# A three-stage transformer layer: softmax inverses read back from DRAM in the final stage, new order tables in the local stage

## The edit

**Local stage.** The order tables of all engines are new, and a second set of tables (`SP_LAST`, `PE_LAST`, ...) orders the last chunk. GpSimd's and VectorE's products are placed 1.0 slots ahead instead of 0.5. The skewed copy of the attention weights through DRAM (store, wait for it, load) is two steps of SyncE, so that other steps can stand between store and load. The mean of each layer norm: VectorE adds the two channel halves, and TensorE does one matmul in place of two.

```diff
-LEAD = 0.5
+LEAD = 1.0
-    (11.78, "skew", 0), (13.2, "skew", 1), (14.72, "fold_load", 28),
+    (-14.214, "fold_load", 28), (-13.932, "skew_out", 0),
+    (-13.838, "skew_in", 0), (-13.599, "fold_load", 29), (-12.532, "skew_out", 1), (-11.405, "skew_out", 2),
-    (-13.53, "fold", 0), (-12.84, "fold", 1), (-12.14, "h_mean", 0), (-10.65, "fold", 2),
+    (-54.243, "fold", 12), (-30.613, "fold", 13), (-26.538, "fold", 14), (-17.749, "fold", 15), (-17.414, "fold_out", 3),
+    (-14.336, "h_mean", 0), (-11.442, "fold", 16), (-10.626, "h_var", 0), (-10.239, "fold", 17), (-9.696, "fold", 18),
+PE_LAST = [
+    (93.023, "ahead", 30), (93.938, "ahead", 31), (105.246, "y", 0), (111.329, "ahead", 32), (115.301, "ahead", 33),
...
-def order_of(steps, lead=0):
+def order_of(steps, last, lead=0):
     at = [(SLOTS * j + s - lead, j, "products", s) for j in range(NG) for s in range(SLOTS)]
-    at += [(SLOTS * j + pos, j, what, i) for pos, what, i in steps for j in range(NG) if ONCE.get(what, j) == j]
+    at += [(SLOTS * j + pos, j, what, i) for j in range(NG) for pos, what, i in (last if j == NG - 1 else steps)
+           if ONCE.get(what, j) == j]
...
-    def mean(self, pe, x):
-        for k in range(KC):
-            mm = pe.matmul(self.PS[:, self.bank, :], self.ones[:, :], x[:, k, :], start=(k == 0), stop=(k == KC - 1))
-        mm.then_inc(self.mean_ps, 1)
+    def add_halves(self, dve, x):
+        dve.tensor_tensor(self.xm[:, 0, :], x[:, 0, :], x[:, 1, :], ALU.add).then_inc(self.added, 1)
+
+    def mean(self, pe, n):
+        pe.wait_ge(self.added, n)
+        pe.matmul(self.PS[:, self.bank, :], self.ones[:, :], self.xm[:, 0, :], start=True, stop=True).then_inc(self.mean_ps, 1)
...
-                elif what == "skew":
+                elif what == "skew_out":
...
-                                 attn[:, w % 2, :, 0:NEAR]).then_inc(skew_stored, 16)
-                    sp.wait_ge(skew_stored, 16 * (w + 1))
+                                 attn[:, w % 2, :, 0:NEAR]).then_inc(skew_stored[w % 2], 16)
+                elif what == "skew_in":
+                    skew = D["skew"][w % 2, :]
+                    sp.wait_ge(skew_stored[w % 2], 16 * (w // 2 + 1))
                     need(sp, edge_ps, w - 1)
```

```diff
+def invert(dve, F, c):
+    if c < NG - 1:
+        dve.wait_ge(F["total_ld"], 16 * TILES * (NG - 1))
+    else:
+        dve.wait_ge(F["last_total_ld"], 16 * TILES)
+    dve.reciprocal(F["total"][c], F["total"][c]).then_inc(F["inverse_ready"], 1)
+
+def store_inverse(sp, D, F, c):
+    sp.wait_ge(F["inverse_ready"], c + 1)
+    for q in range(TILES):
+        sp.dma_start(D["r_d"][c, :, q * P:(q + 1) * P], F["total"][c][SLOT * q:SLOT * q + H, :]).then_inc(F["inverse_stored"], 16)
+
+def load_inverse(sp, D, F, c):
+    for k in range(KC):
+        src = D["r_d"][c, 8 * k:8 * k + 8, :].unsqueeze(1).broadcast_to([8, HD, CH])
+        sp.dma_start(F["inv"][c][:, k, :], src).then_inc(F["inverse_ld"], 16)
+
+def divide(dve, F, c):
+    dve.wait_ge(F["inverse_ld"], 16 * KC * (NG - 1 if c < NG - 1 else NG))
...
+    dve.tensor_tensor(F["oT"][c], F["oT"][c], F["inv"][c], ALU.mult).then_inc(F["o_ready"], 1)
...
-            for y in (ITERS - 2, ITERS - 1):
-                output(y)
-            sp.wait_ge(o_stored, 16 * 8 * ITERS)
+            output(ITERS - 2)
+            for c in range(NG - 1):
+                store_inverse(sp, D, F, c)
+            sp.wait_ge(F["inverse_stored"], 16 * TILES * (NG - 1))
+            for c in range(NG - 1):
+                load_inverse(sp, D, F, c)
+            output(ITERS - 1)
...
+            for c in range(NG):
+                pool.memset(F["total"][c], 1.0).then_inc(F["filled"], 1)
+            pool.wait_ge(F["filled"], NG)
+            for c in range(NG - 1):
+                pool.wait_ge(o_stored, 16 * 8 * (HG * NCH if c < NCH else BATCH * HG * NCH - NCH + c % NCH + 1))
+                load_totals(pool, D, F, c)
+                load_outputs(pool, D, F, c)
+                load_rest(pool, D, F, c)
+            load_rest(pool, D, F, NG - 1)
...
+            iteration(ITERS - 1, last=True)
+            for c in range(NG - 1):
+                invert(dve, F, c)
+            for c in range(NG - 2):
+                divide(dve, F, c)
```

```diff
-                if more:
-                    spread_inverse(c + 1)
-                ln.var(pe, n, BANKS_LN)
...
+            for c in range(NG):
+                ln.mean(pe, c + 1, MEAN_BANK)
+                if c:
+                    feed(c - 1, 1)
+                ln.var(pe, c + 1, VAR_BANK)
+                if c < last:
+                    project(c + 1, 0)
+                ln.back(pe, c + 1, MEAN_BANK)
+                if c < last:
+                    project(c + 1, 1)
+                feed(c, 0)
+            feed(last, 1)
...
             for c in range(NG):
+                ln.center(dve, c + 1, MEAN_BANK, xc[c])
+                if c:
+                    update(c - 1, 0)
+                    update(c - 1, 1)
+                if c == 0:
+                    divide(dve, F, last - 1)
+                if c == 1:
+                    invert(dve, F, last)
+                if c == 3:
+                    divide(dve, F, last)
+                ln.inverse(dve, c + 1)
+                if c < last:
+                    add(c + 1, 0)
+                ln.normalise(dve, c + 1, MEAN_BANK)
+                if c < last:
+                    add(c + 1, 1)
+                    add_both(c + 1)
```

More of the change, by code:

```diff
@@ L72 @@
 RANK = [ON_POOL[:_m].count(ON_POOL[_m]) for _m in range(END)]
[L75 to L97, removed]
-        for k in range(KC):
-            mm = pe.matmul(self.PS[:, banks[0], :], self.ones[:, :], x[:, k, :], start=(k == 0), stop=(k == KC - 1))
-        mm.then_inc(self.mean_ps, 1)
[L102 to L135, removed]
@@ L501, in step @@
                                  vb[:, :, :, :].rearrange("p k h d -> p k (h d)")).then_inc(vb_stored, 16)
-            for j, what, i in order_of(SP_STEPS):
+            for j, what, i in order_of(SP_STEPS, SP_LAST):
                 if what != "products":
@@ L576, in ahead_load @@
                     pool.dma_start(qs[rows, x, :, :], D["q_d"][Q_STACK[n], :, 0:GRP, (1 + x) * CH:(2 + x) * CH]).then_inc(ahead_ld, 16)
-            for j, what, i in order_of(POOL_STEPS, LEAD):
+            for j, what, i in order_of(POOL_STEPS, POOL_LAST, LEAD):
                 if what == "products":
@@ L660, in step @@
                 elif what == "h_mean":
[L661 removed]
                     if j:
                         pe.wait_ge(prod_d_ready, (j - 1) * N_DVE + HALF_D)
[L664 removed]
+                    hn.mean(pe, j + 1)
                 elif what == "h_var":
@@ L731, in step @@
                     pe.wait_ge(x_updated, 2 * j + i + 1)
-                    tn.mean(pe, xc)
+                    tn.mean(pe, 2 * j + i + 1)
                 elif what == "t_var":
@@ L752, in step @@
                     project_tokens(TAIL_BANK[i], wqkv_b[:, :, 2 * C:3 * C], tn.xm, 2 * i).then_inc(vb_ps, 1)
-            for j, what, i in order_of(PE_STEPS):
+            for j, what, i in order_of(PE_STEPS, PE_LAST):
                 if (j, what, i) == (0, "products", 0):
@@ L857, in step @@
                              PS[:, TAIL_BANK[i], :].rearrange("p (s h d) -> p s h d", s=2, d=HD)).then_inc(vb_sb, 1)
-            for j, what, i in order_of(ACT_STEPS):
+            for j, what, i in order_of(ACT_STEPS, ACT_LAST):
                 if (j, what, i) == (0, "products", 0):
@@ L955, in step @@
                     dve.tensor_tensor(xc[:, :, :], xc[:, :, :], PS[:, 6:8, :], ALU.add).then_inc(x_updated, 1)
+                elif what == "t_add":
+                    dve.wait_ge(x_updated, 2 * j + i + 1)
+                    if i == 0:
+                        need(dve, qkb_ps, 2 * j)
+                        need(dve, vb_ps, 2 * j)
+                    tn.add_halves(dve, xc)
                 elif what == "t_center":
@@ L986, in step @@
                                       ALU.subtract).then_inc(qparts_ready, 1)
-            for j, what, i in order_of(DVE_STEPS, LEAD):
+            for j, what, i in order_of(DVE_STEPS, DVE_LAST, LEAD):
                 if (j, what, i) == (0, "products", 0):
@@ new lines, in final_buffers, with place @@
+    taken = [0, 0]
+    def place(room, n):
+        first = taken[room]
+        taken[room] += n
+        return rooms[room][:, first:first + n]
+    F.update((n, []) for n in ("xc", "oT", "mtc", "total", "inv"))
+    for c in range(NG):
+        for n in ("xc", "oT", "mtc"):
+            width = C if n == "mtc" else CH
+            F[n].append(own[n][:, c] if c < EARLY else place(c % 2, KC * width).rearrange("p (k t) -> p k t", k=KC))
+        F["total"].append(own["total"][:, c] if c < EARLY else place(c % 2, P))
+        F["inv"].append(place(c % 2, KC * CH).rearrange("p (k t) -> p k t", k=KC))
@@ L1024, in load_totals @@
+    F["bcc"] = [own["bcc"][:, c] for c in range(NG)]
```

(137 more changed lines are left out.)

385 lines of the change are left out of this document (192 added, 193 removed).

## What the kernel has to compute

```python
x = x + local_attention(layernorm(x))   # 44 offsets back in time per token: 0..40, 96, 128, 384
x = x + ffn(layernorm(x))               # 8 groups of 512 tokens, (x W1 + b1) W2 + b2, no activation between
x = x + rope_attention(layernorm(x))    # full softmax over the 2048 keys of a batch
x = x + ffn(layernorm(x))
```

```python
b, l, d = x.shape
qkv = (x @ Wqkv).reshape(b, l, 3, H, DH)
q, k, v = qkv[:, :, 0], qkv[:, :, 1], qkv[:, :, 2]
q = q * cos + rotate_half(q) * sin
k = k * cos + rotate_half(k) * sin
attn = softmax(einsum('bqhd,bkhd->bhqk', q, k) * DH ** -0.5)
out = einsum('bhqk,bkhd->bqhd', attn, v).reshape(b, l, d) @ Wo
```

## Where the time went without the edit

| what | value |
|---|---|
| median of three runs | 2540.14 us (2531.29 to 2546.05) |
| the profiled execution | 2537.85 us, span 2536.1 us |
| TensorE matmul busy | 2399.3 us, 95% |
| VectorE busy | 1913.0 us, 75% |
| ScalarE busy | 1589.3 us, 63% |
| GpSimd busy | 740.9 us, 29% |
| full attention, by its work in 20 us windows | from about 945 to about 2406 us |

### Profiler output for the unedited kernel

How to read it: one execution, slowest core, us unless ns; L and a number is a source line. 1 busy time by engine, 2 the same in 40 slices (tenths; PEclk the granted TensorE clock), 3 DMA queues, 4 the chain that set the end, 5 groups by cost and what they waited for, 6 DMA issues and landing times. The chain is left out here.

```text
span 2536.1 us, 49835 instructions
## 1 busy us (share of the span) xinstructions
PE 2399.3 (95%) x15128; PEld 943.6 (37%) x15128; DVE 1913.0 (75%) x2247; ACT 1589.3 (63%) x3664; POOL 740.9 (29%) x975
## 2 busy tenths in 40 slices
PE   7989999999997869999999999999999999999888
PEld 4545455545544322323333323333332333332244
DVE  4866777776774758888888888888888888888255
ACT  1255566566655217777777777777777777777710
POOL 4668787777774014201010020020000000020020
PEclk9999999999998769999999999999999999999999
DMA  6634444454557229514022031040000000010051
GB/s 220 175 90 118 127 135 126 124 142 121 134 135 134 86 80 112 69 29 45 3 42 32 4 53 19 5 64 8 5 19 5 4 17 5 11 55 3 4 154 42
DMA packets 243703, 174.47 MB, mean 69 GB/s; under 512 B 106006, under 2 KB 214694, under 8 KB 243590
## 3 DMA queue, kind: packets, MB, share of 16 engines
q1 hardware_dynamic: 209228, 112.70, 17.1%
q0 software_dynamic: 15024, 41.25, 10.7%
q10 hardware_dynamic: 19344, 19.12, 2.4%
HBM read 116.19 MB, written 48.05 MB: 65 GB/s over the span
## 5 line engine op out<-in xcount | busy, mean ns | idle before, releaser
L1302 DVE TENSOR_REDUCE mx<-ps_m 128x1 f32<-128x1024 f32 x992 | 1168.2, 1219 | 220.1 <-PE ps_m L1187 213.2
L1288 ACT ACTIVATE pr<-ps_s 128x512 f32<-128x512 f32 x2048 | 1115.3, 598 | 334.0 <-PE ps_s L1216 309.6
L1216 PE MATMUL ps_s<-qs,ks 99*128 (+1 forms) x2048 | 702.9, 382 | 16.7 <-SPq L1084 9.8
L1187 PE MATMUL ps_m<-ks,qs 96*128 (+1 forms) x1984 | 593.5, 380 | 0.2 <-issue 0.2
L1225 PE MATMUL ps_o<-pr,vg 128*32 128x512 f32 x4096 | 545.5, 605 | 0.2
L547 POOL TENSOR_TENSOR qs<-ks 128x512 f32<-128x512 f32 x336 | 409.5, 1244 | 152.1 <-PE PSa L632 123.6
L1216 PEld LDWEIGHTS ps_s<-qs,ks 99*128 (+1 forms) x2048 | 195.9, 96 | 648.7 <-issue 437.5
L1128 POOL DMA_DIRECT2D vg<-vb_d x24 | 19.7, 819 | 1181.0 <-PE ps_o L1225 1073.6
L1187 PEld LDWEIGHTS ps_m<-ks,qs 96*128 (+1 forms) x1984 | 192.3, 98 | 175.1 <-issue 9.8
L878 DVE TENSOR_TENSOR ks<-PSa,ks 128x512 f32<-128x512 f32 x368 | 232.4, 677 | 6.3 <-PE PSa L632 5.8
L632 PE MATMUL PSa<-ks,sj 128*32 128x512 f32 x736 | 206.5, 618 | 2.0 <-issue 1.1
(11 more groups left out here) (174 smaller groups left out, 2237.3 us busy)
## 6 DMA issues: line engine op xcount, KB each, us to landing
qs<-skew SPq DMA_DIRECT2D x64, 512.0 KB
ks<-k_d POOLq DMA_DIRECT2D x48, 256.0 KB, 9.0
qs<-q_d POOLq DMA_DIRECT2D x180, 64.0 KB, 9.0
skew<-attn SPq DMA_DIRECT2D x64, 164.0 KB, 4.4
tail_room<-in_W SPq DMA_DIRECT2D x32, 256.0 KB, 3.3
tail_room<-in_W2T SPq DMA_DIRECT2D x32, 256.0 KB, 3.8
vb_d<-vb SPq DMA_DIRECT2D x8, 1024.0 KB, 5.6
q_d<-qparts ACTq DMA_DIRECT2D x16, 384.0 KB, 3.5
```

The costliest lines, as they stand in the source:

```text
L1187: mm = pe.matmul(ps_m[:, u % 2, kc * CH:(kc + 1) * CH], qs[0:KROWS, bass.ds(nq, 1), j, qt * P:(qt + 1) * P].rearrange("p a t -> p (a t)"), ...
L1216: pe.matmul(ps_s[:, op % SB, :], ks[0:KROWS + PARTS, bass.ds(slot, 1), j, kt * P:(kt + 1) * P].rearrange("p a t -> p (a t)"), qs[0:KROWS + ...
L1288: act.activation(pr[:, kt % 4, j, :], ps_s[:, op % SB, :], ACT.Exp, scale=HD ** -0.5).then_inc(p_ready, 1)
L1302: dve.tensor_reduce(mx[:, j * TILES + qt, half:half + 1], ps_m[:, u % 2, :], AX_X, ALU.max).then_inc(m_read, 1)
```

## Measured

New time over old: 0.9671, so faster.

The changed kernel took 2455.16 us (median of four runs, 2452.14 to 2459.12) against 2540.03 us: a ratio of 0.9671, with a 95% interval of 0.9637 to 0.9704. It is 85 us faster. Its profiled execution has a span of 2457.4 us.

A forecast was written before the change was run, and what follows sets the result against it. TensorE, busy 95% of the span, was taken to bound the local stage's middle, but not alone the last chunk. Terms 14 + 28 + 2 + 24 = 68 us, cut to 60 for additions on the path: 2480 us, range 2445 to 2518 us.

The forecast's parts named there:

- 24 means give 14.5 us: Local stage: each mean loses one of two TensorE matmuls of about 0.61 us; 24 means over eight chunks give 14.5 us.
- named as a risk: Local stage: each VectorE addition of about 0.7 us stands ahead of its mean and may put a wait there.
- 20 us from the last chunk's own tables: Last chunk of the local stage: own tables and the split copy recover half the idle time between 780 and 940 us.
- 8 us from the tables elsewhere: Local stage outside the last chunk: the new order tables give 8 us; order and last-chunk gains called the weakest term.
- 2 to 3 us from the dropped maxima: Full attention: 12 maxima are dropped, giving 2 to 3 us.
- The final stage, 24 us: Final stage, 131 us before: fewer matmuls and multiplications, less a perhaps longer start, give 24 us net.
- the spreading matmuls: Final stage: these matmuls go from a TensorE busy over 90% of most windows, 17.4 us.
- half of the means: Final stage: half of the mean matmuls go from TensorE, about 7.5 us.
- the start 5 us longer: Start of the final stage: expected not to become shorter, perhaps 5 us longer, as inverses must come back first.
- the six multiplications that leave the stage: Final stage: the multiplications of six chunks, 1.22 us each, leave the stage.
- The round trip: End of attention: seven chunks' sums are inverted, stored, read back and multiplied in one iteration of about 40 us.
- The reading, put at 14 us by its bytes: End of attention: reading back 3.7 MB of inverses at 265 GB/s takes 14 us alone.

## Looking back

### Why the prediction was right in its sum and wrong in its parts

**The main cause.** The local stage gives 65 of the 79 us by which the spans differ, between its first and its last product. The cause is the new order of steps together with the larger lead of the products (1.0 slots in place of 0.5). The lead says how far ahead of TensorE's matmul GpSimd and VectorE place the product that it reads, in slots of the common order. With the old order and the old lead put back in the new kernel, the time is 2513.92 us, 0.9922 of before against 0.9671: 63 us lost. With two matmuls per mean on both sides, the two together are worth 51 us (2515.17 us with the new final stage alone, 2464.46 us with everything new but the mean). Neither half does it alone. The new order with the old lead takes 2502.06 us (0.9862), the old order with the new lead 2529.25 us (0.9985). Counted by these ratios from the old order and old lead, the order alone gives 15 us, which is at the edge of what the intervals tell apart, the lead alone costs 16 us, both give 63 us.

Why they need each other is read from TensorE's waits in the stretch with products. In the kernel before it waited 33.4 us for ScalarE, for the transposed copies (20.5 us) above all, and only 2.4 us for products, so a larger lead had little to gain there. The new order takes those waits away (8.2 us are left), and TensorE then reaches its product matmuls before their products are ready: with the old lead it stands 25.0 us before them in 682 us, with the new lead 3.6 us. In the old order the new lead adds waits instead: TensorE stands 13.6 us before ScalarE's softmax in place of 1.8 us, and the waits for transposed copies and outputs stay (11.8 and 8.2 us, with the old lead 16.8 and 7.6 us). Each engine executes its table in sequence, so an operand that comes late holds up what stands behind it. The Trainium skill's page "PSUM — Partial Sum Buffer", section "Engine vs sequencer instructions", says that matmuls start and complete in program order. The trace agrees as far as it goes: with the lead of 0.5 the stretch is 43.6 us longer for the same matmuls (5535 records against 5537). The waits are shown; that precisely they carry the 63 us, and not a mixture with positions elsewhere, is argued. A part is no wait: the product matmuls are busy 412.9 us before and 397.5 us after, and over 411 us in every trace of the old order, whatever the lead. Why is open.

The clock has a share too. With the new order and the old lead TensorE idled 45.5 us of 682.2 at a mean granted clock of 0.97, and it was busy 16.2 us longer than in the new kernel, where it idled 18.1 us of 638.6 at 1.00. That the idle time brought the lower clock is not shown: with the old order and the old lead it idled 51.3 us of 721.1 at 0.99, and the profiled execution at 0.97 was the slowest of its four. At the border to the final stage of the new kernel the profile shows a clock of 1.00 from 2334 to 2346 us and of 0.50 from 2356 to 2363 us, after TensorE had stood idle since 2344.5 us. The Trainium skill's page "TensorE: Matmul & The Clock Gate", section "What's actually happening", names two levels, 1.2 and 2.4 GHz, with activity releasing the higher one; the 1.00 and the 0.50 at this border agree with two such levels, and means such as 0.97 and the 0.73 in the tail of the last chunk before fit a clock that spends a part of the time at the lower.

**Step by step.**

- *TensorE bounds the middle of the local stage, so a matmul off it comes back as time; 24 means give 14.5 us.* The size was taken wrongly: a record of 0.61 us was counted as a matmul, while each float32 matmul stands as two records, with 0.97 us of busy time for both (46.6 us for 48). The traces show 18.0 us off TensorE. As time, putting the second matmul of each mean back into the new kernel cost 14 us by the ratios and 9 us by the medians (2464.46 us). In the old order the new mean gave 1 us (2513.92 us, against 2515.17 us with the new final stage alone). All of these carry some 10 us of uncertainty. In the old order TensorE was not the whole bound: its busy time fell by 18.4 us and its idle time rose by 11.2 us; 7.4 us of its waits there are for VectorE's sums of the halves, which the prediction had named as a risk. Where the forecast of 14.5 us was met, in the new order, it was by luck: too small a matmul and too full a return cancel.
- *20 us from the last chunk's own tables.* Missed. After the last product the stage takes 166.7 us before and 165.7 us after; in the other traces it takes 157.4 to 165.7 us with the old tables and 161.8 to 169.7 us with the new ones. Low clock and much idle time made it look like the place to gain; the new tables left it as long as it was. What bounds it was not tested.
- *8 us from the tables elsewhere.* This is the step that failed most. Tables and lead together are worth 63 us, and the stretch with the products has them. The forecast took TensorE at 95% of the whole span as nearly full; in the product stretch it was busy 685.1 of 725.7 us, which left 40.6 us of idle time, of which 33.4 us were waits for ScalarE, and the product matmuls took 15.4 us more than in the new kernel. It also put no number on the one line `LEAD`, which is worth 48 us in the new order.
- *2 to 3 us from the dropped maxima.* Borne out: with the new final stage alone the attention took 1460.7 us in place of 1463.6 us, one trace of each. In the profiled execution of the new kernel a wait of 4.6 us for a row of maxima hides it.
- *The final stage, 24 us: the spreading matmuls and half of the means less, the start 5 us longer.* The mechanism was right, the size too high by some 7 us. From the first mean to the end 24.2 us are gained, the start loses 7.6 us, and the stage gives 16.7 us; alone, with the dropped maxima, it gave 18 us (2515.17 us, 0.9928). The two matmul terms make 24.9 us in the prediction and 23.8 us in the traces; less 5 us for the start they give 20, so the 24 counted some 4 us for the rest, as the six multiplications that leave the stage. These gave nothing: they stand at its start now, one behind another from 2355.9 to 2362.8 us, while TensorE waits. The half of the means, about 7.5 us, is half of 15.1 us, of which the row that it names shows 11.3 us. The round trip fails to hide: it was given an iteration of about 40 us, but only 26.5 us of it lay beside the attention, and it took 44.1 us with its multiplications. The reading, put at 14 us by its bytes, took 21.5 us from the first load's issue to the first multiplication. SyncE takes 14.6 us to issue the 28 stores and 11.7 us for the 14 loads, the multiplications begin 9.8 us after the last load is issued, and the last one ends 17.6 us after the last copy of the attention.

The sum of the parts was 68 us, cut to 60; the measured gain is 85 us. That the range held it is luck in its parts: the tables and the lead, put at 8 us, were short by 43 to 55 us, the last chunk's tables were too long by some 19 us and the final stage by 7 us.

### What to carry to other kernels

When every engine runs a fixed order, the lead of a producer and the positions of all other steps are one parameter: test them together, as each may look useless or harmful alone. An engine that is 94% busy still has 6% to give: in the stretch of 725.7 us that was 40.6 us, and the new kernel gained 22.5 us of it. A round trip through DRAM that is to hide behind the last iteration has to be counted with its issues and with the work that waits for it, not only with its bytes.

### What the runs showed of the hardware

- A float32 matmul of 128x128 by 128x512 stands in the trace as two records of about 0.6 us that overlap. Busy time for both was 0.97 us where two such matmuls follow one another (46.6 us for 48) and 1.19 us where they stand alone (28.6 us for 24). Counting matmuls by records, or costing one by the mean of a record, misleads.
- On SyncE's queue the 28 small stores of inverses (8 KB each) were issued in 14.6 us, 0.52 us each, and the 14 loads of 256 KB in 11.7 us, 0.84 us each. The issuing filled 26.3 of the 27.4 us from the first store to the issue of the last load; the data of the loads (3.7 MB) had landed 9.8 us after that.
- The row of 12 KB that carries the maxima held TensorE for 4.6 us once in the trace of the new kernel; it was issued at 959.4 us, while GpSimd issued its loads of keys and queries. In the kernel before it held TensorE for 0 us, and in traces of three kernels with the same attention code as the new one for 6.2, 1.0 and 0.8 us. What decides it was not tested.
